# Lots of six pairs and four deep buffers in the plain segment sums of a four-layer graph network

**Profile.** How to read it: one execution, slowest core, us unless ns; L and a number is a source line. 1 busy time by engine, 2 the same in 40 slices (tenths; PEclk the granted TensorE clock), 3 DMA queues, 4 the chain that set the end, 5 groups by cost and what they waited for, 6 DMA issues and landing times. The chain is left out here.

```text
span 8349.7 us, 93727 instructions
## 1 busy us (share of the span) xinstructions
PE 5124.8 (61%) x23669; PEld 3376.9 (40%) x23669; DVE 5132.6 (61%) x19615; ACT 1944.7 (23%) x4999; POOL 5667.3 (68%) x5712
## 2 busy tenths in 40 slices
PE   3444443444424445498998988988787888534433
PEld 3333333444424444343333333333277777433333
DVE  4333364444534555676998888888888887533334
ACT  0000032222212222310332232323254545400001
POOL 7777717777647777311777777777767777377775
PEclk8555565555655555699999999999899999755555
DMA  2111113333233333287888888788767777111111
GB/s 74 51 51 51 50 41 77 78 77 77 67 71 77 77 77 80 66 330 303 254 250 250 246 246 248 240 244 245 211 189 211 211 212 210 37 51 51 51 51 52
DMA packets 434052, 1155.52 MB, mean 138 GB/s; under 512 B 106020, under 2 KB 147332, under 8 KB 420600
## 3 DMA queue, kind: packets, MB, share of 16 engines
q0 software_dynamic: 295984, 849.83, 36.4%
q1 hardware_dynamic: 123068, 275.08, 9.8%
q10 hardware_dynamic: 14476, 24.62, 0.9%
HBM read 1016.58 MB, written 132.52 MB: 138 GB/s over the span
## 5 line engine op out<-in xcount | busy, mean ns | idle before, releaser
L953 POOL DMA_INDIRECT gat_ring<-gat_table,psrc_idx x1664 | 1622.0, 975 | 778.0 <-issue 495.5
L589 DVE TENSOR_TENSOR acc<-acc,bank 128x129 f32 (+1 forms) x1664 | 480.3, 289 | 1241.4 <-PE bank L552 1196.5
L1936 POOL DMA_INDIRECT pair<-right_table,idx_r_idx x782 | 785.1, 1004 | 355.5 <-issue 215.8
L2087 POOL DMA_INDIRECT msg<-left_table,pidx_idx x832 | 807.4, 970 | 279.9 <-issue 229.8
L1936 POOL DMA_INDIRECT acc<-left_table,idx_l_idx x782 | 801.3, 1025 | 238.4 <-issue 212.4
L521 POOL DMA_INDIRECT gcn_sum_ring<-gcn_table,src_idx x782 | 772.6, 988 | 275.0 <-issue 237.1
L521 POOL DMA_INDIRECT gin_sum_ring<-in_x,src_idx x782 | 772.9, 988 | 250.7 <-issue 237.1
L1975 PE MATMUL bank<-pair,ident 128*128 128x512 f32 x1564 | 835.8, 617 | 68.3 <-DMA pair<-right_table,idx_r_idx 67.7
L1998 ACT ACTIVATE positive<-acc 128x512 f32<-128x512 f32 x782 | 492.4, 630 | 1575.8 <-DVE acc L2026 1575.8
L552 PE MATMUL bank<-gcn_sum_ring,gcn_sum_hot 128*128 x1664 | 417.9, 431 | 621.9 <-DMA gcn_sum_ring<-gcn_table,src_idx 588.0
L1017 PE MATMUL bank<-gat_ring,gat_hot 128*128 128x130 f32 x3328 | 721.8, 393 | 118.0 <-DVE gat_hot L1137 116.1
(11 more groups left out here) (554 smaller groups left out, 9418.3 us busy)
## 6 DMA issues: line engine op xcount, KB each, us to landing
gat_place<-local_rows SPq DMA_DIRECT2D x128, 416.0 KB, 3.9
left_table<-rel_out SPq DMA_DIRECT2D x49, 1032.0 KB, 5.1
right_table<-rel_out SPq DMA_DIRECT2D x49, 1032.0 KB, 3.9
feat<-attr_rows SPq DMA_DIRECT2D x194, 256.0 KB, 5.7
gat_ring<-gat_table,psrc_idx POOLq DMA_INDIRECT x1664
types<-type_rows SPq DMA_DIRECT2D x98, 256.0 KB, 4.5
msg<-left_table,pidx_idx POOLq DMA_INDIRECT x832
gin_sum_ring<-in_x,src_idx POOLq DMA_INDIRECT x782, 2.5
```

Source lines behind the costliest of these rows:

```text
L953: e.indirect_dma_start(ring[:, at:at + TROW], None, table[:, :], bass.IndirectOffsetOnAxis(ap=ed["psrc"][:, i:i + 1], axis=0)).then_inc(*g ...
L1936: e.indirect_dma_start(to[j % NG][:, n * LROW:(n + 1) * LROW], None, tab[:, :], bass.IndirectOffsetOnAxis(ap=idx[:, i:i + 1], axis=0)).the ...
L2087: e.indirect_dma_start(rows[j % NG][:, n * LROW:(n + 1) * LROW], None, left[:, :], bass.IndirectOffsetOnAxis(ap=ed["pidx"][:, i:i + 1], ax ...
```

**Timings so far.**

- time, median: 8347.71 us
- profiled execution: 8351.51 us, span 8349.7 us
- PE busy: 5124.8 us (61%)
- PEld busy: 3376.9 us (40%)
- DVE busy: 5132.6 us (61%)
- ACT busy: 1944.7 us (23%)
- POOL busy: 5667.3 us (68%)
- gin_sum: first gather to last: 18.4 to 1037.2 us
- gcn_sum: first gather to last: 7276.3 to 8286.0 us

**Computes.**

```python
# layer 0
agg = jax.ops.segment_sum(x[src], dst, num_segments=N)
h = (1.0 + eps) * x + agg          # then two dense layers with batch norm
...
# layer 3
norm = deg_inv_sqrt[src] * deg_inv_sqrt[dst]
h = x @ W
msg = h[src] * norm[:, None]
out = jax.ops.segment_sum(msg, dst, num_segments=N) + b
return jax.nn.relu(out)
```

**Change tried.** In the two plain sums a lot has six pairs instead of four (the last one four). A PSUM bank holds three products at a stride of 130 columns instead of two at 256, and a lot takes one of four pairs of banks instead of one of three. Four buffers of one-hot tiles are used in turn for all lots; before there were three, and four more that held the tiles of the lots behind the last gather, made half-way through. The registers with the places in the ring and in the accumulator are loaded per lot of six, before per eight pairs.

```diff
--- before.py
+++ after.py
@@ -40,6 +40,7 @@
 PLAN_AT = 40
 GR = 13
 HQ = 4
+SQ = 6
 PAIR = 2
 CHN = H * R
 SPAN, FRONT, RUN = 32, 16, 4
@@ -495,18 +496,15 @@
 
 def aggregate_rows(k, c, ed, name, table, acc, width, plan=None, end=None):
     with ExitStack() as own:
-        NQ, Q, NH, NP2, NBATCH = 22, HQ, 3, 3, PAIRS // HQ
-        EARLY, ENDS = NBATCH // 2, (TILES - 1) // Q
-        late = 4
+        NQ, Q, NH, NP2 = 22, SQ, 4, 4
+        NBATCH = -(-PAIRS // Q)
         ring = k.sb(f"{name}_ring", RING * TROW, ctx=own)
-        hot = [k.sb(f"{name}_hot{j}", Q * P, ctx=own) for j in range(NH + late)]
-        premade = lambda b: ENDS <= b < ENDS + late
-        hot_of = lambda b: hot[NH + b - ENDS if premade(b) else b % NH]
+        hot = [k.sb(f"{name}_hot{j}", Q * P, ctx=own) for j in range(NH)]
         got = k.slots("pool_dma", NQ)
-        filled, hot_made, product, added, chained, end_made = k.begin(
-            "filled", "hot_made", "product", "added", "dve", "meaned")
+        filled, hot_made, product, added, chained = k.begin("filled", "hot_made", "product", "added", "dve")
+        many = lambda b: min(Q, PAIRS - b * Q)
         size = lambda b: min(Q, TILES - b * Q)
-        sums = lambda b, n: k.psum[2 * (b % NP2) + n // 2][:, n % 2 * 256:n % 2 * 256 + width]
+        sums = lambda b, n: k.psum[2 * (b % NP2) + n // 3][:, n % 3 * TROW:n % 3 * TROW + width]
         if plan:
             plan.begin()
         with k.nc.Block() as block:
@@ -543,14 +541,13 @@
                 for b in range(NBATCH):
                     if b * Q < TILES:
                         e.wait_ge(*got[b % NQ].at(b // NQ * Q + size(b), 16))
-                    if b * Q % BATCH == 0:
-                        at = k.regs(ENG.PE, ed["ring_row"], b * Q, BATCH, (RING - 1) * TROW)
-                    e.wait_ge(*(end_made.at(b - ENDS + 1) if premade(b) else hot_made.at(b + 1 - (late if b > ENDS else 0))))
+                    at = k.regs(ENG.PE, ed["ring_row"], b * Q, many(b), (RING - 1) * TROW)
+                    e.wait_ge(*hot_made.at(b + 1))
                     if b >= NP2:
                         e.wait_ge(*added.at(b - NP2 + 1))
-                    for n in range(Q):
-                        m = e.matmul(sums(b, n), hot_of(b)[:, n * P:(n + 1) * P],
-                                     ring[:, bass.ds(at[(b * Q + n) % BATCH], width)], start=True, stop=True)
+                    for n in range(many(b)):
+                        m = e.matmul(sums(b, n), hot[b % NH][:, n * P:(n + 1) * P],
+                                     ring[:, bass.ds(at[n], width)], start=True, stop=True)
                     m.then_inc(*product.up())
 
             @block.vector
@@ -564,32 +561,26 @@
                 e.wait_ge(*filled.now())
                 if plan:
                     e.wait_ge(*plan.dve.now())
-                def make(b, made):
-                    e.tensor_tensor(
-                        hot_of(b)[:, :].rearrange("p (t n) -> p t n", n=P),
-                        c["node_iota"][:, :].unsqueeze(1).to_broadcast([P, Q, P]),
-                        over(ed["local"][:, b * Q:(b + 1) * Q], P), ALU.is_equal).then_inc(*made.up())
-
                 for i in range(NBATCH + 1):
-                    if i < NBATCH and not premade(i):
+                    if i < NBATCH:
                         if i >= NH:
                             e.wait_ge(*product.at(i - NH + 1))
-                        make(i, hot_made)
-                    if EARLY <= i < EARLY + late:
-                        make(ENDS + i - EARLY, end_made)
+                        e.tensor_tensor(
+                            hot[i % NH][:, 0:many(i) * P].rearrange("p (t n) -> p t n", n=P),
+                            c["node_iota"][:, :].unsqueeze(1).to_broadcast([P, many(i), P]),
+                            over(ed["local"][:, i * Q:i * Q + many(i)], P), ALU.is_equal).then_inc(*hot_made.up())
                     if end and OWN_AT <= i < OWN_AT + NB:
                         end.own_vector(e, i - OWN_AT, chained, added)
                     b = i - 1
                     if b >= 0:
-                        if b * Q % BATCH == 0:
-                            at = k.regs(ENG.DVE, ed["acc_row"], b * Q, BATCH, (NB - 1) * ROW)
+                        at = k.regs(ENG.DVE, ed["acc_row"], b * Q, many(b), (NB - 1) * ROW)
                         e.wait_ge(*product.at(b + 1))
-                        for n in range(Q):
-                            into = acc[:, bass.ds(at[(b * Q + n) % BATCH], width)]
+                        for n in range(many(b)):
+                            into = acc[:, bass.ds(at[n], width)]
                             add = e.tensor_tensor(into, into, sums(b, n), ALU.add)
                             if b or n:
                                 add.wait_op(*(chained if n else added).now(), "sem-ge")
-                            add.then_inc(*(added if n == Q - 1 else chained).up())
+                            add.then_inc(*(added if n == many(b) - 1 else chained).up())
                 if end:
                     end.vector(e)
 
@@ -2483,7 +2474,7 @@
     def scalar(self, e, added):
         a3, v3 = blocks3(self.acc, ROW), blocks3(self.val)
         for b in range(NB):
-            e.wait_ge(*added.at(-(-(b + TILES) // HQ) if b < NB - 1 else PAIRS // HQ))
+            e.wait_ge(*added.at(-(-(b + TILES if b < NB - 1 else PAIRS) // SQ)))
             e.activation(v3[:, b, :], a3[:, b, 0:F], ACT.Relu, scale=self.dinv[:, b:b + 1]).then_inc(*self.relued.up())
         for q in range(2):
             self.norm.root_scalar(e, q)
```

**After the run.** Run time stayed within half a per cent, up by 0.33%.

| | before | after |
|---|---|---|
| time, median | 8351.3 us (8347.7 when the prediction was made) | 8380.6 us |
| ratio, 95% interval | | 1.0033 (1.0023 to 1.0044) |
| span of the profiled execution | 8349.7 us | 8395.5 us |
| gin_sum: first gather to last | 18.4 to 1037.2 us | 18.8 to 1050.0 us |
| gin_sum: last gather to first load of the next stage | 28.1 us | 32.2 us |

The kernel got slower by about 29 us, 0.33%. The prediction was 8343 us, a gain of some 5 us.

The account below looks back on a forecast made before the run. The prediction took GpSimd's gathers to bound both plain sums. From 8347.7 us it took 14 us saved on held gathers and added 7 us behind the last gathers, 8341 us; it named 8343 us, range 8310 to 8400.

Parts of the forecast that it names:

- The gathers bound both sums, and deeper banks and more buffers answer to no wait.: Both plain sums: 782 GpSimd gathers, 988 ns busy each, 275.0 us idle between them, almost all "issue"; deeper PSUM answers no wait.
- A gather is held by the one-hot op, and the change acts on the time through that.: Plain sums: a gather starting inside VectorE's one-hot op takes 1.24 us for 0.95; most of 30 us per sum before.
- In lots of six the op would overlap the next gather's start by 0.3 us in each lot and cost 0.18 us, 23 us per sum.: Plain sums: one-hot op of 0.95 us, 0.18 us lost times 130 lots, 23 us per sum for 30; 14 us saved.
- a register load in every lot puts every lot at the same place of the gathers' period: Plain sums: lots started 5.78 and 4.5 us apart, giving two phases before; six pairs load registers every lot, giving one phase.
- The work behind the last gathers costs 7 us more, 3 us per sum of it for the tiles no longer made early.: Behind each sum's last gather: 3 us more without early tiles and 0.5 us of register load; together +7 us.
- That the kernel could end slower, if the op falls just ahead of a gather in every lot.: Plain sums: each lot's gather held 0.8 us, 104 us per sum for 30, 8503 us; slower by over 2% had chance 0.02.
- The milder case of this: Plain sums: the longer one-hot op at a milder phase, 0.45 us, giving 8412 us; no chance of its own given.

**Why the prediction was wrong.**

The change made the kernel slower by 0.33%, about 29 us, because it lengthened the gathers that GpSimd issues, and these bound both sums. A gather that started while VectorE's one-hot op ran was held until about the end of the op (what was left of it less 0.13 us). With lots of six pairs the op lasts 0.95 us instead of 0.68, and in about half the lots it held a gather by more than 0.4 us: 77 gathers held by 0.47 us on average in 950 us of the last sum, where before it was 89 by 0.31 us. What put the op there is the loads of six registers: every second one began 8 bytes off a 16-byte boundary and took 1.47 us for 0.82 on TensorE, which moved the lot, and with it the next one-hot op, along the gathers' period. With every load from a boundary the kernel took 8340.7 us. The mean gather rose from 988 to 1004 ns, times 782 gathers and two sums 25 us. The work behind the last gathers took 8.8 us more. With the op's row 0 to 127 read from PSUM (and three pairs of PSUM banks for four) no gather was held to speak of: the mean gather fell to 952 and 948 ns and the time to 8304.8 us. So the one-hot op with two inputs in SBUF lengthened 77 gathers in 950 us by 0.47 us each, and with one in SBUF and one in PSUM nine in 910 us by 0.1 us each.

Point by point:

- *The gathers bound both sums, and deeper banks and more buffers answer to no wait.* Right. The idle time between gathers stayed at 275 us, and with three pairs of banks instead of four the kernel lost nothing that showed. The one-hot tiles were still made one lot ahead of the adds.
- *A gather is held by the one-hot op, and the change acts on the time through that.* Right as a mechanism. A held gather lost what was left of the op less 0.13 us. Two ops of three pairs in the place of one of six brought the time to 8325.6 us, since a gather waited only for the op that ran (0.16 us lost with 0.75 us of the pair left).
- *In lots of six the op would overlap the next gather's start by 0.3 us in each lot and cost 0.18 us, 23 us per sum.* This step failed. It was worked out on the belief that a register load in every lot puts every lot at the same place of the gathers' period. The loss was some 42 us per sum, (1004 - 950) ns times 782, which is 0.32 us per lot. The lots did not fall at one place: about half held a gather by more than 0.4 us, mostly 0.5 to 0.7 us, and most others by nothing or next to nothing.
- The reason is the register load itself, which the prediction took to cost the same each time. Six registers are 24 bytes, and every second load began 8 bytes off a 16-byte boundary; in the trace these took 1.47 us for 0.82 on TensorE and 1.41 us for 0.81 on VectorE. With eight registers loaded from the boundary below, 0.60 us each time, and lots of six as they are, the lots started 7.7 us apart without turns. The mean gather was then 980 and 981 ns, which is 0.18 us lost per lot, the very size that the prediction had put, though single lots ranged from 0 to 0.7 us. The time was 8340.7 us: nearly the kernel that the prediction had reckoned with, at 8343 us. So the fall from the forecast gain to the measured loss is these loads, shown by that run (some 37 us by the ratios).
- *The work behind the last gathers costs 7 us more, 3 us per sum of it for the tiles no longer made early.* Near in size (8.8 us), but by luck. Left out alone, in the kernel before, the early tiles were worth 0.7 and 1.1 us, and with the register loads on a boundary the two stretches were 6.6 us shorter. The loads are most of it.
- *That the kernel could end slower, if the op falls just ahead of a gather in every lot.* The milder case of this, 0.45 us in every lot, was put at 8412 us. About half of the lots lost 0.4 us or more, and the mean over all lots was 0.32 us.
- The prediction's own terms add up to 8341 us and not to the 8343 us that it names; nothing rests on the 2 us.

The terms add up for every run, to within the interval of its ratio. The mean gather against 988 ns, and the stretches behind the last gathers against 91.8 us of before, give these sums beside the measured medians' ratio times 8350 us:

| kernel | mean gather, last and first sum | gathers, us | behind them, us | sum, us | measured, us |
|---|---|---|---|---|---|
| after | 1004, 1004 ns | +25 | +8.8 | +34 | +28 |
| after, register loads from a boundary | 980, 981 ns | -12 | +2.2 | -10 | -9 |
| after, one-hot op in two halves | 964, 967 ns | -35 | +8.5 | -27 | -26 |
| after, row 0 to 127 in PSUM | 952, 948 ns | -59 | +9.4 | -50 | -46 |
| after, lots of four | 952, 960 ns | -50 | +1.6 | -48 | -58 |
| before, no early tiles | 990, 990 ns | +3 | +1.8 | +5 | +3 |

The strict turns speak for the place where a load begins. Loads of 24 bytes laid end to end never cross the lines of 32 or 64 bytes in strict turns (two or three times in every four, and two or three times in every eight), and here exactly every second load was long. What stays open: why such a load takes longer, what a load does that begins 4 or 12 bytes off, and register loads moved ahead of TensorE's wait, none of which was tried.

**What to carry to other kernels.**

Where GpSimd issues the gathers that bound a loop, look at the lengths of single gathers and at which VectorE op each long one starts in. Here, with the two tensors of the one-hot op in SBUF, what was left of the op when the gather started was paid for, all but 0.13 us, and with its constant in PSUM nothing was, but for 0.1 us in nine of over 100 gathers. The loss depended on where the op fell in the gathers' period (with the same op of 0.68 us the mean gather was 988 ns before the change and 952 ns with even lots of four), so it moves with anything that shifts the lots, and an estimate has to place every lot of a pattern, not one. Keep the first word of each register load on a 16-byte boundary: take four or eight registers at a time, or load from the boundary below. Eight took 0.60 us here, and six took 0.81 us from a boundary and 1.41 us from 8 bytes off one (VectorE's loads).

**What the runs showed of the hardware.**

- A register load of six words took 0.82 us on TensorE and 0.81 us on VectorE from a 16-byte boundary, and 1.47 and 1.41 us from 8 bytes off one. Eight words from a boundary took less than six, 0.59 and 0.60 us, and four took 0.33 and 0.35 us, in the run with lots of four.
- A gather that had begun 0.18 us ahead of the one-hot op was not lengthened, and the op kept its 0.95 us, as it did where it held a gather. In four cases a gather began only 0.01 to 0.03 us behind the op's start. There the gather kept its 0.95 us, and the op took 1.00 to 1.01 us.
- Larger lots were the dearer ones: with six pairs to a lot the kernel took 8380.6 us, and with four and all else as after the change 8293.7 us, 0.7% less than before, for the op of 0.68 us fitted between two gathers' starts in nearly every lot.
